# The second stacking step of each pair and layer is issued by GpSimd instead of SyncE

**Trace summary.** How to read it: one execution, slowest core, us unless ns; L and a number is a source line. 1 busy time by engine, 2 the same in 40 slices (tenths; PEclk the granted TensorE clock), 3 DMA queues, 4 the chain that set the end, 5 groups by cost and what they waited for, 6 DMA issues and landing times.

```text
span 262.4 us, 7353 instructions; the slowest of 8 cores (261.3 to 262.4 us)
## 1 busy us (share of the span) xinstructions
PE 250.2 (95%) x2794; PEld 202.2 (77%) x2794; DVE 207.8 (79%) x516; ACT 192.9 (73%) x335; POOL 64.3 (24%) x54
## 2 busy tenths in 40 slices
PE   7899999999999999999999999999999899999894
PEld 5699987788899768867687767687666676869894
DVE  6369857786786999699899998879879777796852
ACT  1016479897778968989988999894799999927510
POOL 9012321203830640007603149001300001204000
PEclk9999999999999999999999999999999999999999
DMA  5996666833468428055000550027100100001011
GB/s 129 267 309 192 184 167 157 223 109 89 119 202 239 128 49 233 5 143 142 3 1 4 142 141 5 1 46 187 52 3 3 48 3 0 2 2 46 0 50 46
DMA packets 11920, 25.41 MB, mean 97 GB/s; under 512 B 3175, under 2 KB 6510, under 8 KB 11886
## 3 DMA queue, kind: packets, MB, share of 16 engines
q1 hardware_dynamic: 11022, 24.33, 34.1%
q10 hardware_dynamic: 864, 0.61, 1.1%
HBM read 9.02 MB, written 1.22 MB: 39 GB/s over the span
## 4 chain that ended last, share of the span: by engine, by line
PE 43%; DVE 23%; ACT 15%; issue 7%; DMA 6%; SPq 3%; POOL 1%; ACTq 0%; DVEq 0%
PE psum L739 25%; ACT probs L1172 6%; PE psum L957 4%; DVE neg_max L1383 4%; PE psum L915 4%; DMA hid_rest<-in_x 3%; PE psum L1053 3%; ACT xn L1137 2%; DMA k_st_b<-qk_lo 2%; ACT hid L1197 2%; DVE qk_lo L1376 2%; PE psum L900 2%; PE psum L989 1%; PE psum L766 1%; DVE xT L1368 1%
## 5 line engine op out<-in xcount | busy, mean ns | idle before, releaser
L1172 ACT ACTIVATE probs<-psum 99x792 f32<-99x792 f32 x96 | 73.7, 832 | 9.2 <-PE psum L739 8.9
L1383 DVE TENSOR_REDUCE neg_max<-psum 99x4 f32<-99x788 f32 x48 | 45.0, 971 | 3.5 <-PE psum L739 3.2
L1225 POOL TENSOR_TENSOR rstd_b<-ve_b,neg_half 99x8 f32<-99x8 f32 (+1 forms) x8 | 10.7, 1337 | 126.2 <-DVE ve_b L1334 126.2
L1197 ACT ACTIVATE hid<-psum,bias_fc 128x396 f32<-128x396 f32 x48 | 26.1, 587 | 14.2 <-PE psum L739 13.4
L739 PE MATMUL psum<-probs,vt_a 99*32 99x198 f32 (+1 forms) x384 | 19.9, 335 | 0.3 <-ACT probs L1172 0.3
L739 PE MATMUL psum<-probs,vt_b 99*32 99x198 f32 (+1 forms) x384 | 19.4, 334 | 0.0
L1376 DVE SCALAR_TENSOR_TENSOR qk_lo<-psum,q_scale,qk_hi 128x396 fp32r<-128x396 f32 x24 | 14.1, 625 | 6.1 <-ACT qk_hi L1151 6.1
L739 PE MATMUL psum<-q_st_b,k_st_b 64*99 64x198 f32 x192 | 17.1, 278 | 1.2 <-issue 0.5
L739 PE MATMUL psum<-k_st_b,q_st_b 63*99 63x198 f32 x192 | 16.3, 273 | 1.2 <-DVE neg_max L1383 0.5
L739 PEld LDWEIGHTS psum<-q_st_b,k_st_b 64*99 64x99 f32 x192 | 11.5, 161 | 7.6 <-issue 4.0
L957 PE MATMUL psum<-w_fc_l,img_high 128*99 128x192 f32 x120 | 16.9, 255 | 0.1
(11 more groups left out here) (152 smaller groups left out, 585.6 us busy)
## 6 DMA issues: line engine op xcount, KB each, us to landing
img<-in_x SPq DMA_DIRECT2D x12, 297.0 KB, 5.1
q_st_a<-qk_hi SPq DMA_DIRECT2D x16, 148.5 KB, 2.8
k_st_a<-qk_hi SPq DMA_DIRECT2D x16, 148.5 KB, 2.9
q_st_b<-qk_hi SPq DMA_DIRECT2D x16, 148.5 KB, 2.8
k_st_b<-qk_hi SPq DMA_DIRECT2D x16, 148.5 KB, 2.9
q_st_a<-qk_lo SPq DMA_DIRECT2D x8, 148.5 KB, 3.0
k_st_a<-qk_lo SPq DMA_DIRECT2D x8, 148.5 KB, 3.3
q_st_b<-qk_lo SPq DMA_DIRECT2D x8, 148.5 KB, 2.8
```

What stands on the lines that cost most here:

```text
L1172: nc.scalar.activation(probs[0:T, 2 * (w % GROUPS) + n % 2, :, :], psum[0:T, t:t + 2, 0:TP], func, bias=bias)\
L1197: ins = nc.scalar.activation(hid[:, k, :], psum[:, t, 0:TP], ACT.Gelu, bias=bias_fc1[:, n % 6:n % 6 + 1])
L1225: nc.gpsimd.tensor_tensor(rstd[k][:, first:2, :], ve[k][:, first:2, :], neg_half[:, 4 * first:8].rearrange("p (a b) -> p a b", b=4), ALU.p ...
L1383: nc.vector.tensor_reduce(dst, src, AX.X, ALU.max, negate=True).then_inc(sem[f"bank_read{t}"], 1)
```

**Starting point.**

| | us |
|---|---|
| median of 3 runs (264.09 to 288.27) | 264.15 |
| profiled execution, device time | 264.26 |
| its span, slowest core (all: 261.3 to 262.4) | 262.4 |
| PE busy | 250.2 (95%) |
| DVE busy | 207.8 (79%) |
| ACT busy | 192.9 (73%) |
| POOL busy | 64.3 (24%) |

**Task.**

```python
h = tok(x, W, b, class_token, pos_embed)
h = h + attn_a(_layernorm(h))          # attn = relu(1 + qk + qk**2 / 2), divided by its row sum
h = h + ffn(_layernorm(h))
# inside ffn:  x = x + softmax_attn(_ln(x)) @ w_proj ;  return x + mlp(_ln(x))
# one half of the images sums three branches with 12, 6, 4 heads and 192, 96, 64 channels
```

**Change tried.** Where both stack steps were SyncE's, now only step 0 is. Step 1, with its waits and its six DMAs, is in GpSimd's walk through the list, at the same place in it.

```diff
@@ sync_step
-            if what == "stack":
+            if (what, n) == ("stack", 0):
 
                 sp.wait_ge(sem["qk_hi_ready"], plan.upto("qk_hi_ready", (p, x, "qk", 2)))
                 if p == 0:
@@ pool_step
             hp, yp = h[p], y[p]
+            if (what, n) == ("stack", 1):
+
+                pool.wait_ge(sem["qk_hi_ready"], plan.upto("qk_hi_ready", (p, x, "qk", 2)))
+                if p == 0:
+                    pool.wait_ge(stacks_clear, 4)
+                else:
+                    wait_full(pool, (p - 1, x, "score", (6, 11)[n]))
+                for side, dst, rows in ((0, q_st, (0, 1)), (1, k_st, (0, 2))):
+                    for g in rows:
+                        r = 64 * side + 32 * n
+                        pool.dma_start(dst[x][g:128:4, 3 * n:3 * n + 3, :].bitcast(f32), qk_hi[r:r + 32, :, :])\
+                            .then_inc(sem[f"stack_in_{x}{n}"], 16)
+
+                wait_read(pool, [(p, x, "qk", 2)])
+                for side, dst, g in ((0, q_st, 2), (1, k_st, 1)):
+                    r = 64 * side + 32 * n
+                    pool.dma_start(dst[x][g:128:4, 3 * n:3 * n + 3, :].bitcast(f32), qk_lo[r:r + 32, :, :])\
+                        .then_inc(sem[f"stack_in_{x}{n}"], 16)
             if what == "stats" and n % 2:
 
                 pool.wait_ge(sem["var_ready"], plan.upto("var_ready", step))
```

**Outcome.** The kernel now needs 6.1% more time.

| | before | after |
|---|---|---|
| median, us (4 runs each) | 264.53 | 281.46 |
| ratio, 95% interval | | 1.061 (1.057 to 1.065) |
| span of the profiled execution, us | 262.4 | 278.1 |

A forecast was written before the change was run, and what follows sets the result against it. It took TensorE in its fixed order (95% busy) and the short chains feeding it as the bound. Delays of 5 to 12 us at three large places and some 4 at small ones, about half absorbed, gave +6: 270 us, range 265 to 278.

The forecast's parts named there:

- SyncE's queue is not on the path, so nothing much is to be gained: TensorE's only recorded wait for a stack DMA was 0.4 us, so landing step 1 earlier brings at most some 0.4 us.
- Two queues at once may make step 0 land a microsecond or two later, once, within the range: Step 0 may land later by a microsecond or two once, with both queues running; counted as inside 265 to 278 us.
- GpSimd needs 1 us per issue, 6 us for six, and rstd of pair 1 moves by 1.4 to 3.6 us: At (0, a), six GpSimd issues before pair 1's rstd move it from 30.48 to 32 to 34 us, delaying xn and transposes.
- 5 to 12 us at three places and some 4 at the small ones: Delays summed over (0, a), (2, a) and the rstd at 119.51, plus two or three later places of 1 to 2 us.
- Step 1 of (2, a) is issued after the additions: Step 1 follows the addition ending at 71.2 us, so pair 3's rstd moves from 72.73 to 75 or 77: 2.3 to 4.5 us.
- The rstd at 119.51 us and those near 154 and 183 stand behind step 1 and are delayed: Rstd at 119.51 waits behind issues from 117.06, 1.4 to 3.6 us; places near 154 and 183 give 1 to 2 each.
- Half of it is absorbed: Other work in the list absorbs about half of the delays at the large and small places, leaving +6 us.

**Why the prediction was right in its direction and wrong in its mechanism and size.**

The forecast was 270 us, range 265 to 278, with slower by over 2% a little likelier than not. Measured were 281.5, ratio 1.061 (1.057 to 1.065).

**The main cause.** The stack DMAs were in one queue, in the order in which they were needed: step 0, step 1, then the weights. With step 1 in GpSimd's queue the two run side by side through the same DMA engines. The total is hardly faster (228 GB/s from 31 to 35 us of the changed kernel, 222 from 32 to 36 of the kernel before), and what is needed first lands late: the median from issue to landing for k_st_a went from 2.9 to 5.3 us. With the DMAs of GpSimd shrunk from 148.5 KB to 2 KB, all else as changed, the kernel took 267.9 us: that traffic is 13.5 of the 16.9 us. Some 11 of them are an estimate of what the running side by side costs, directly and through TensorE's clock; 2.4 arise at (3, b), where step 1 is issued late, behind GpSimd's own work, and after all of step 0. The Trainium skill states in "DMA: Bandwidth & Descriptors", section "Issuing engines are not separate DMA queues", that DMAs of SyncE, ScalarE and GpSimd interleave on the same 16 engines, and that issuing from several saves only issue time. The trace agrees: the engines went from 87% busy to 98% in these windows, with 222 and 228 GB/s moved. It shows besides that SyncE's issue slows beside a full second queue, from 0.6 to some 2 us for one DMA (1.34 was the longest for a qk_lo DMA before).

**Point by point.**
- *SyncE's queue is not on the path, so nothing much is to be gained.* Right as to the gain: TensorE's recorded wait for it was 0.4 us, and neither the change nor any experiment got below the kernel before. But the chain that ended last held one stack DMA before already, with 4.92 us, so there was next to no slack for a later landing.
- *Two queues at once may make step 0 land a microsecond or two later, once, within the range.* This is the step that failed. It was named and sized as a side effect. What it measured in place of 1 to 2 us is 13.5 us for the second queue's traffic: 2.6 us of TensorE's wait for step 0 at (0, a), 8.0 us to land for the last DMA of step 1 at (2, a) where 3.9 was the longest before, and at (0, b) a last DMA of step 0 that landed 11.3 us after the first issue instead of 7.9, each with more behind it. A warning was readable beforehand: from 32 to 36 us of the kernel before, SyncE's queue alone kept the DMA engines 87% busy at 222 GB/s. A queue that already keeps the engines that busy leaves a second one little but a share of its own.
- *GpSimd needs 1 us per issue, 6 us for six, and rstd of pair 1 moves by 1.4 to 3.6 us.* Wrong: 0.53 us each, 3.4 us for six, and rstd moved by 0.6 us (1.3 against the start of step 0). With that delay in place and only the traffic gone, the kernel lost nothing up to 63 us, and 3.4 us in all, where the prediction had 5 to 12 us at three places and some 4 at the small ones, halved. The sensitivity was judged rightly: with all DMAs SyncE's and 4.2 us of idle work on GpSimd instead, which moved that rstd by 2.8 us, the kernel took 269.8 us.
- *Step 1 of (2, a) is issued after the additions.* Right, the loss was elsewhere: less the rstd behind it than step 1 itself, which landed late beside the weights, while ScalarE waited 3.83 us for it.
- *The rstd at 119.51 us and those near 154 and 183 stand behind step 1 and are delayed.* The order was wrong for the first and the last. In the changed kernel the rstd comes first there and the DMAs behind it, so that the DMAs wait, not the rstd. At (3, b) that made step 1 4.4 us late and cost 3.4 us; with step 1 of (2, a) and (3, b) given back to SyncE the kernel took 277.2 us and had regained those 3.4 us there. At the first of them it cost nothing. Near 154 us step 1 does stand before the rstd, which still came only 0.1 us later than the 12.0 inherited.
- *Half of it is absorbed.* Absorption depends on the place. From 108 to 194 us none of the changed steps cost anything, though at (3, a) the two steps ran side by side and the last DMA took 6.45 us to land; at (1, b) and (2, b) GpSimd began step 1 2 to 5 us after SyncE had issued all of step 0. In the first 100 us nearly all did cost time, and behind TensorE's waits the granted clock was lower (0.51 from 90 to 96 us, after 6 us in which TensorE was busy for 2.86), which made later work take longer too, such as 3.62 us for 20 matmuls that had taken 2.00. The prediction had no term for it. TensorE was busy 6.8 us longer in all for the same matmuls; how much of the 16.9 us that is was not isolated, as some of it may lie where TensorE would have waited anyway.

**What to carry to other kernels.**

Look at the DMA share and the GB/s where the DMAs in question run before moving some of them to another queue: where one queue keeps the engines as busy as here (81 to 87%), its order is a priority list, and a second queue destroys it. A queue that the profile never shows anyone waiting for can still carry that order. And when a step is moved to another engine's fixed walk, write down for each place which of the two stands first, the step or the engine's own work, because one case delays the work and the other the step.

**What the runs showed of the hardware.**

- GpSimd issues a plain DMA of 148.5 KB in 0.53 us, and one of 2 KB in 0.53 us too; SyncE needs 0.6 us for the former. GpSimd's issue was not slowed in these traces while SyncE's rose from 0.6 to as much as 2.3 us beside it.
- A small DMA is not spared: at (2, a) a DMA of 2 KB from GpSimd took 5.4 us to land while the weights were loading through SyncE's queue, against 1.5 us at best elsewhere.
- Removing a delay moved the loss elsewhere: with step 1 of (2, a) and (3, b) given back to SyncE, TensorE's wait at (0, b) went from 1.23 to 4.82 us, and the granted clock behind it was 0.50 for 4 us.
- TensorE's waits cost more than their own length: of the 15.7 us by which the span grew, 8.9 are TensorE idle and 6.8 the same matmuls taking longer, at a mean granted clock of 0.975 instead of 1.000.
